# Attention and experts kernel: clipped terms of sigma on GpSimd, ranks, values and a memory round at other places

### What does this kernel compute?

```python
x = x + attn(layernorm(x)); x = x + ffn(layernorm(x))
# attn
q, k, v = x @ Wq.T, x @ Wk.T, x @ Wv.T          # q: 4 x 8 heads of 16, k and v: 8 heads of 16
probs = softmax(einsum('bsqhd,bthd->bqhst', qh, kh) * scale)
a_dot = einsum('bqhst,bthd->bsqhd', probs, vh)
sigma_q = elu(q.reshape(b, s, 4, 128))          # max(q, 0) + min(exp(q), 1) - 1
a_mem = sigma_q @ memory / (sigma_q @ memory_norm)
out = a_dot * (1 - w) + a_mem * w
# ffn: sigmoid router, top 4 of 16 experts (512 -> 2 x 192 -> 512), weighted sum, and a shared expert
```

### Which lines change?

The elu was: ScalarE takes exp(q), then relu(1 - exp(q)), then relu(q), and GpSimd subtracts. It becomes: ScalarE takes exp(q) alone, and GpSimd makes min(exp(q), 1) - 1 and max(q, 0) and adds them. The copy of q out of PSUM now waits for the sigma of the unit before, since GpSimd reads q. In the tables the v projection goes from place -3 to -7, the third memory round from 30 to 29, and the ranks from 17 to 16 for most units; their matmuls on TensorE stand between the value products for t=2 and t=3. The first unit keeps the old elu.

```diff
@@ -258,18 +258,25 @@
     APART_C = 12
     SOONER = {"residual": -18, "stats": (-12, -10), "norm": -8, "T": (-4, -3), "logits": -2, "router": -1, "best": 0,
               "chosen": 1, "rank": 4, "weights": 5, "slots": 6, "scatter": 7}
-    USUAL = {"residual": -10, "stats": (-4, 0), "norm": 0, "T": (4, 8), "logits": 9, "router": 12, "best": 13,
-             "chosen": 14, "rank": 17, "weights": 19, "slots": 23, "scatter": 24}
+    LAST = {"residual": -10, "stats": (-4, 0), "norm": 0, "T": (4, 8), "logits": 9, "router": 12, "best": 13,
+            "chosen": 14, "rank": 17, "weights": 19, "slots": 23, "scatter": 24}
+    USUAL = LAST | {"rank": 16}
 
     def places_of(c):
 
         if c == NU - 4:
             return USUAL | {"scatter": 25}
         if c == NU - 1:
-            return USUAL | {"stats": (-4, -4)}
+            return LAST | {"stats": (-4, -4)}
+        if c == NU - 2:
+            return LAST
         return SOONER if c == NU - 3 else USUAL
 
-    MEMORY_OF_1 = {23: 8, 28: 9, 30: 10, 31: 11}
+    def between_halves(place):
+
+        return place - 0.5
+
+    MEMORY_OF_1 = {23: 8, 28: 9, 29: 10, 31: 11}
     MEM_ROUNDS = [[(0, 0), (0, 1), (0, 2)], [(0, 3), (1, 0), (1, 1)], [(1, 2), (1, 3)]]
 
     def schedule(of_a, of_c, b):
...
@@ -513,12 +520,23 @@
                 pool.dma_start(dst[:, :, bass.ds((a % 2) * UT, UT)],
                                parts[h * DH:(h + 1) * DH].rearrange("p q s t -> p (q s) t")).then_inc(s_qk[qk_of(h)], 16)
 
+        def elu_of_0(j):
+
+            wait(s_eq1, (2, 1)[j])
+            wait(s_rl, (2, 1)[j])
+            of = slice(2 * j, 2 * j + 2)
+            pool.tensor_tensor(sig[:, of], sig[:, of], sg[:, of], ALU.subtract).then_inc(s_sig, 1)
+
         def elu(a, j):
 
+            wait(s_eq, 2 * a + (2, 1)[j])
+            wait(s_amp, MEM * a)
+            of = slice(2 * j, 2 * j + 2)
+            pool.tensor_scalar(sg[:, of], sg[:, of], 1.0, -1.0, ALU.min, ALU.add).then_inc(s_eq1, 1)
+            pool.tensor_scalar(sig[:, of], qf[:, of], 0.0, 0.0, ALU.max, ALU.add).then_inc(s_rl, 1)
             wait(s_eq1, 2 * a + (2, 1)[j])
             wait(s_rl, 2 * a + (2, 1)[j])
-            of = slice(2 * j, 2 * j + 2)
-            pool.tensor_tensor(sig[:, of], sig[:, of], sg[:, of], ALU.subtract).then_inc(s_sig, 1)
+            pool.tensor_tensor(sig[:, of], sig[:, of], sg[:, of], ALU.add).then_inc(s_sig, 1)
 
         def add_x(a):
 
...
@@ -605,8 +623,8 @@
             rstd(a, *FIRST_STATS[a][1:], s_mv, s_rst, s_rstd)
         for t in range(2):
             norm(2, t)
-        elu(0, 1)
-        elu(0, 0)
+        elu_of_0(1)
+        elu_of_0(0)
         clear_sums()
         elu(1, 1)
         elu(1, 0)
...
@@ -652,6 +670,9 @@
 
             def q_out(j):
                 act.wait_ge(s_proj, 4 * a + (4, 3)[j])
+                if a > 0:
+
+                    act.wait_ge(s_sig, 2 * a)
                 act.activation(qf[:, 2 * j:2 * j + 2], ps_misc[:, :].rearrange("p (q t) -> p q t", q=2),
                                ACT.Copy).then_inc(s_qf, 1)
 
...
@@ -662,21 +683,8 @@
                     act.wait_ge(s_sig, 2 * a)
                 act.activation(sg[:, 2 * j:2 * j + 2], qf[:, 2 * j:2 * j + 2], ACT.Exp).then_inc(s_eq, 1)
 
-            def below(j):
-
-                act.wait_ge(s_eq, 2 * a + (2, 1)[j])
-                act.activation(sg[:, 2 * j:2 * j + 2], sg[:, 2 * j:2 * j + 2], ACT.Relu, bias=1.0,
-                               scale=-1.0).then_inc(s_eq1, 1)
-
-            def relu_q(j):
-                if a > 0:
-
-                    act.wait_ge(s_amp, MEM * a)
-                act.activation(sig[:, 2 * j:2 * j + 2], qf[:, 2 * j:2 * j + 2], ACT.Relu).then_inc(s_rl, 1)
-
-            return {-12: [lambda: xnT_out(0)], -11: [lambda: xnT_out(1)], -3: [v_out], 1: [k_out], 7: [lambda: q_out(1)],
-                    7.5: [lambda: exp_q(1)], 8.5: [lambda: below(1)], 12: [lambda: relu_q(1)], 15: [lambda: q_out(0)],
-                    15.5: [lambda: exp_q(0)], 16.5: [lambda: below(0)], 20: [lambda: relu_q(0)]}
+            return {-12: [lambda: xnT_out(0)], -11: [lambda: xnT_out(1)], -7: [v_out], 1: [k_out], 7: [lambda: q_out(1)],
+                    7.5: [lambda: exp_q(1)], 15: [lambda: q_out(0)], 15.5: [lambda: exp_q(0)]}
 
         def of_c(c):
 
...
@@ -742,23 +750,13 @@
             act.wait_ge(s_parts, n)
             act.sem_inc(s_acf, 1)
 
-        def elu_of(a, j):
+        def elu_of_0(j):
             of = slice(2 * j, 2 * j + 2)
-            if a > 0:
-
-                act.wait_ge(s_sig, 2 * a)
-                act.sem_inc(s_acf, 1)
-            act.wait_ge(s_qf, 3 * a + (3, 2)[j])
+            act.wait_ge(s_qf, (3, 2)[j])
             act.activation(sg[:, of], qf[:, of], ACT.Exp).then_inc(s_eq, 1)
-            act.wait_ge(s_eq, 2 * a + (2, 1)[j])
+            act.wait_ge(s_eq, (2, 1)[j])
             act.activation(sg[:, of], sg[:, of], ACT.Relu, bias=1.0, scale=-1.0).then_inc(s_eq1, 1)
-
-        def relu_of(a, j):
-            if a > 0:
-
-                act.wait_ge(s_amp, MEM * a)
-                act.sem_inc(s_acf, 1)
-            act.activation(sig[:, 2 * j:2 * j + 2], qf[:, 2 * j:2 * j + 2], ACT.Relu).then_inc(s_rl, 1)
+            act.activation(sig[:, of], qf[:, of], ACT.Relu).then_inc(s_rl, 1)
 
         def front():
 
...
@@ -779,8 +777,7 @@
             xT_out(1)
             for j in (1, 0):
                 q_out(0, j)
-                elu_of(0, j)
-                relu_of(0, j)
+                elu_of_0(j)
             split_done(1)
             k_out(1)
             for j in (1, 0):
...
@@ -799,11 +796,11 @@
             split_done(4)
             for h in range(1, NH // 2):
                 act.dma_start(first_parts_to(1, h), first_parts_of(1, h)).then_inc(s_qkf[qk_of(h)], 16)
-            for j in (1, 0):
-                elu_of(1, j)
-            for j in (1, 0):
-                relu_of(1, j)
-            for task in unit2[-3]:
+            of_1 = of_a(1)
+            for p in (7.5, 15.5):
+                for task in of_1[p]:
+                    task()
+            for task in unit2[-7]:
                 task()
             for a in range(2):
                 for h in range(NH // 2, NH):
...
@@ -875,7 +872,7 @@
 
             later = 7 if a == 3 else 0
             return {-27 + later: [lambda: a_stats(0)], -26 + later: [lambda: a_stats(1)],
-                    23: [lambda: mem_out(0)], 28: [lambda: mem_out(1)], 30: [lambda: mem_out(2)]}
+                    23: [lambda: mem_out(0)], 28: [lambda: mem_out(1)], 29: [lambda: mem_out(2)]}
 
         def of_c(c):
 
...
@@ -1031,7 +1028,7 @@
             for a in range(2):
                 for chunk in range(2):
                     split(a, chunk)
-            for p in (23, 28, 30):
+            for p in (23, 28, 29):
                 for task in of_a(0)[p]:
                     task()
 
...
@@ -1114,10 +1111,10 @@
                 mm.then_inc(s_amp, 1)
                 set_free(s_am, MEM * a + n + 1)
 
-            return {-12: [lambda: a_T(0)], -11: [lambda: a_T(1)], -3: [a_v], -1: [lambda: a_k(0)], 1: [lambda: a_k(1)],
+            return {-12: [lambda: a_T(0)], -11: [lambda: a_T(1)], -7: [a_v], -1: [lambda: a_k(0)], 1: [lambda: a_k(1)],
                     5: [lambda: a_q(1, 0)], 6: [lambda: a_q(1, 1)], 7: [lambda: a_q(1, 2)],
                     13: [lambda: a_q(0, 0)], 14: [lambda: a_q(0, 1)], 15: [lambda: a_q(0, 2)],
-                    23: [lambda: a_mem(0)], 28: [lambda: a_mem(1)], 30: [lambda: a_mem(2)]}
+                    23: [lambda: a_mem(0)], 28: [lambda: a_mem(1)], 29: [lambda: a_mem(2)]}
 
         def of_c(c):
 
...
@@ -1151,7 +1148,7 @@
 
             at = places_of(c)
             return {at["T"][0]: [lambda: c_T(0)], at["T"][1]: [lambda: c_T(1)], at["logits"]: [c_logits],
-                    at["rank"]: [c_rank]}
+                    between_halves(at["rank"]) if c < NU - 3 else at["rank"]: [c_rank]}
 
         def body(b):
             at = schedule(of_a, of_c, b)
...
@@ -1219,8 +1216,9 @@
                         if runs(g, 2, NG + 2):
                             scores(g, k, s, (2 * half_ + 1,))
                         if p == 0 and runs(g, 3, NG + 3):
-                            for t in (2, 3):
-                                pv(g - 1, (k + 1) % 4, t, 4 * g - 12 + t)
+                            pv(g - 1, (k + 1) % 4, 2, 4 * g - 10)
+                            at(between_halves(8 * k))
+                            pv(g - 1, (k + 1) % 4, 3, 4 * g - 9)
                         if p == 4 and runs(g, 2, NG + 2):
                             for t in (0, 1):
                                 pv(g, (k + 2) % 4, t, 4 * g - 8 + t)
...
@@ -1271,7 +1269,7 @@
                 mm.then_inc(s_proj, 1)
             set_free(s_xnT, 1)
             pe.wait_ge(s_cst, 6)
-            for a, at in ((2, (-12, -11)), (0, (23, 28, 30)), (2, (-3, -1))):
+            for a, at in ((2, (-12, -11)), (0, (23, 28, 29)), (2, (-7, -1))):
                 for p in at:
```

(4 more changed lines are left out.)

### What did one profiled run look like?

One profiled execution on the slowest core, in us unless ns is written; L12 is line 12 of the kernel. 1 busy time (PEld: TensorE's weight loads), 2 busy tenths in 40 slices (PEclk: granted clock), 3 DMA queues, 4 the chain that ended last, 5 costly groups with the idle time before them and its releaser, 6 DMA issues.

```text
span 2042.5 us, 34932 instructions
## 1 busy us (share of the span) xinstructions
PE 1908.8 (93%) x9240; PEld 986.5 (48%) x9241; DVE 1030.3 (50%) x1989; ACT 983.8 (48%) x1919; POOL 924.5 (45%) x1131
## 2 busy tenths in 40 slices
PE   6799999989989999988988899999999999999996
PEld 5344444444444444444433354555555555555553
DVE  4667777767677677767777525122222212121212
ACT  3266776657567566755766643223233333233230
POOL 3522565666656566655534454133333333333333
PEclk9799999999999999989999999999999999999998
DMA  6413233433334353333334479677777777777789
GB/s 186 115 53 89 61 98 117 144 93 92 123 102 114 101 142 99 93 107 102 98 97 149 151 281 351 167 144 141 143 140 143 142 143 142 142 141 144 141 161 204
DMA packets 158487, 275.60 MB, mean 135 GB/s; under 512 B 28640, under 2 KB 64736, under 8 KB 155552
## 3 DMA queue, kind: packets, MB, share of 16 engines
q0 software_dynamic: 41392, 106.96, 25.7%
q1 hardware_dynamic: 108688, 147.61, 25.6%
q10 hardware_dynamic: 8288, 19.58, 2.7%
HBM read 143.55 MB, written 136.27 MB: 137 GB/s over the span
## 4 chain that ended last, share of the span: by engine, by line
PE 74%; DVE 10%; ACT 5%; DMA 4%; issue 3%; another core or an unknown queue 2%; SPq 1%; POOL 1%; DVEq 0%; POOLq 0%; ACTq 0%
PE ps_gu L1886 20%; PE ps_pv L1194 10%; PE ps_exp L1181 8%; PE ps_max L1167 8%; PE ps_y L1905 7%; DVE mx L957 6%; PE ps_y L1909 4%; PE ps_misc L1087 4%; PE ps_x L1865 3%; ACT prob L707 3%; PE ps_misc L1075 2%; PE ps_misc L1136 1%; PE ps_misc L1101 1%; DMA out<-yt 1%
## 5 line engine op out<-in xcount | busy, mean ns | idle before, releaser
L957 DVE TENSOR_REDUCE mx<-ps_max 128x2 f32<-128x1024 f32 x512 | 618.9, 1220 | 215.7 <-PE ps_max L1167 183.5
L707 ACT ACTIVATE prob<-ps_exp 128x512 f32<-128x512 f32 x1024 | 585.1, 598 | 217.7 <-PE ps_exp L1181 144.3
L1181 PE MATMUL ps_exp<-qs,ks 98*128 98x512 bf16 x1024 | 400.3, 393 | 29.3 <-ACT prob L707 21.0
L1886 PE MATMUL ps_gu<-wts_sb,xT 128*128 x1152 | 402.7, 493 | 0.3 <-issue 0.2
L1167 PE MATMUL ps_max<-ks,qs 96*128 96x512 bf16 x1024 | 318.2, 393 | 9.4 <-DMA ks<-qk_parts 5.1
L1582 POOL DMA_INDIRECT out<-yt,idx x72 | 112.3, 1560 | 470.1 <-ACT yt L1655 463.4
L1886 PEld LDWEIGHTS ps_gu<-wts_sb,xT 128*128 128x128 f32 x1152 | 207.3, 190 | 169.7 <-issue 55.2
L1759 DVE COPY hT<-ps_h 128x384 f32<-128x384 f32 x88 | 49.1, 557 | 469.5 <-PE ps_h L1895 391.2
L1194 PE MATMUL ps_pv<-prob,vs 128*32 128x512 f32 x2048 | 251.2, 609 | 0.0
L1645 ACT ACTIVATE gs<-ps_gu 128x192 f32<-128x192 f32 x176 | 58.2, 330 | 370.9 <-PE ps_gu L1886 331.0
L1181 PEld LDWEIGHTS ps_exp<-qs,ks 98*128 98x128 bf16 x1024 | 101.2, 99 | 211.1 <-ACT prob L707 87.5
(11 more groups left out here) (191 smaller groups left out, 2179.8 us busy)
## 6 DMA issues: line engine op xcount, KB each, us to landing
xt<-rows_by_expert SPq DMA_DIRECT2D x144, 264.5 KB
dnr_sb<-in_dnr SPq DMA_DIRECT2D x144, 128.0 KB
qk_parts<-parts POOLq DMA_DIRECT2D x112, 120.0 KB, 3.6
qs<-qk_parts SPq DMA_DIRECT2D x64, 192.0 KB, 3.0
wts_sb<-in_wts ACTq DMA_DIRECT2D x12, 1024.0 KB, 7.9
x_sb<-in_x SPq DMA_DIRECT2D x16, 512.0 KB, 4.5
qs<-qk_parts SPq DMA_DIRECT2D x64, 128.0 KB, 3.0
x_plus_memory<-am SPq DMA_DIRECT2D x16, 512.0 KB, 5.2
```

The lines of the kernel that those rows point to most:

```text
L707: act.activation(prob[:, s, q], ps_exp[:, q % 2], ACT.Exp, scale=SCALE).then_inc(s_exp, 1)
L957: dve.tensor_reduce(mx[:, k % 2, 4 * s + 2 * p:4 * s + 2 * p + 2], ps_max[:, p], AX_X, ALU.max).then_inc(s_maxd, 1)
L1181: pe.matmul(ps_exp[:, q % 2], ks[0:ROWS + MROWS, kk, s * P:(s + 1) * P], qs[0:ROWS + MROWS, kk, q], start=True, stop=True).then_inc(s_sc, 1)
L1886: mm = pe.matmul(ps_gu[:, i, 0:2 * I], xT[:, i, d], w, start=(d == 0), stop=(d == DC - 1))
```

### How fast was the old version?

| | before |
|---|---|
| time, median of 3 | 2029.34 us |
| profiled execution | 2044.31 us, span 2042.5 us |
| TensorE matmul busy | 1908.8 us (93%) |
| VectorE busy | 1030.3 us (50%) |
| ScalarE busy | 983.8 us (48%) |
| GpSimd busy | 924.5 us (45%) |
| granted TensorE clock, mean | 0.965 |

### What happened to the run time?

New time over old: 1.0326, so slower.

The changed kernel takes 2102.72 us (median of 10 runs, 2091.84 to 2105.38), the kernel before beside it 2033.5 us (2019.72 to 2046.36): a ratio of 1.0326, 95% interval 1.0294 to 1.0358. It is slower, by about 69 us.

The account below looks back on a forecast made before the run. It took TensorE, close to full in the attention stretch, as the bound, with only its waits winnable. A 20 us gain less 10 us of new waits on sigma left 10 net: 2019 us, range 2000 to 2038.

Parts of the forecast that it names:

- a clipped term is a pass like its copy of 128x512, 0.62 us: GpSimd's elu: each clip costs 0.62 us like the copy; two stand ahead of each 1.28 us sum.
- 1.4 had been forecast: Second half of sigma on GpSimd, behind splits and eight stores: the clips add 1.4 us there.
- The slack: Sigma ready at 507.82 us, TensorE's first load at 508.78: 0.96 us, read in one unit, taken for 14.
- not 10: TensorE's new waits on sigma, about 0.5 to 0.9 us in each of 14 units: 7 to 12 us, say 10, lost.
- where the wait would come: TensorE's first load from sigma waits, as GpSimd makes its second half behind splits and eight stores; about 0.5 us.
- 20 us for the moves and the relief of ScalarE: Gain in TensorE's attention-stretch waits from v's move, ScalarE's fewer passes and rank matmuls between value product halves: 20 us.
- the relief of ScalarE: ScalarE loses four passes per unit: 3 us of the 10.3 us that score matmuls wait for exponentials.
- the 8.8 us: Last memory round's wait for ScalarE to copy v out: 8.8 us, removed by moving v four places ahead.
- 6 of the 24.7: V projection's 24.7 us wait on the memory round's normalisation: only 6 gained, as the last memory round inherits the wait.
- The way in which it could end slower: GpSimd hands 2.5 us per unit to second normalisation and later waits: 2044 us; slower by over 1% 0.10.

Follow-up runs that it names:

- the moves alone: Kernel before with only v projection at -7, third memory round at 29, ranks half a step ahead, old elu kept: 2046.45 us, ratio 0.9974.

### Why was the prediction wrong?

The forecast was 2019 us, 2000 to 2038, most likely within 1%. The time was 2102.72 us, 3.3% over before.

**The main cause.** GpSimd's two clipping passes take 1.94 us each, and the second half of sigma, made behind eight stores in GpSimd's queue, comes too late for the memory matmuls. With those two passes alone changed, to a multiplication by 1 and an addition of 0 (the clipping is left out), a pass took 0.62 us and the kernel 2038.76 us, a ratio of 0.9946 to the one before. With the clips kept and the second half of sigma moved ahead of the stores, it took 2030.59 us, 0.9893.

**The step that failed: "a clipped term is a pass like its copy of 128x512, 0.62 us".** The price was carried over from an instruction of the same name and shape but with other operations (multiply by 1, add 0). The trace before held a second row of the same name, shape and float32 output, the first layernorm's subtraction and multiplication, at 2.07 us:

```profile
L476 POOL TENSOR_SCALAR xn<-x_sb,mv,rs 128x512 f32<-128x512 f32 x24 | 49.7, 2074 | 0.5
```

Two rows of one instruction form that differ threefold bar taking either as the price of a third; the range should have spanned both. Sigma comes 2 x 1.94 and 0.18 us for the semaphore between passes later, 4.06 us, where 1.4 had been forecast.

**The slack was read in one unit, and that unit was not the usual one.** The forecast let sigma be ready 0.96 us ahead of TensorE's first load from it in each of 14 units. In the kernel before it was 1.8 to 2.2 us in ten of them, 0.8 to 1.1 in three, and nothing in the first, which already waited 2.9 us. One of the ten:

```profile
649.19 1.28 POOL L521 TENSOR_TENSOR sig<-sig,sg 128x512 f32<-128x512 f32 x1
...
652.62 0.85 PEld L1112 LDWEIGHTS ps_misc<-mem_sb,sig 128*128 128x128 f32 x6
```

4.06 us less 2.15 of slack is a wait of 1.9 us, and this unit waits 1.84 us in the changed kernel. Over all 14 units, 4.06 us less each one's slack is 33.5 us; the waits on sigma grew by 33.3 us, from 2.9 to 36.2 over the whole program. With the forecast's 1.4 us the same sum gives about 3 us and not 10, as ten units would not have waited at all; with the copies in the clips' stead the waits on sigma between 100 and 1000 us were 5.2 us, 2.9 of which were there before. What the forecast did have right is where the wait would come: on the second half of sigma, behind GpSimd's splits and stores.

**The wait cost more than its length.** The forecast charged a wait with its own microseconds. The span grew by 51.1 us: 33.3 us more waiting on sigma, 15.1 us less of TensorE's other idle time, and 32.9 us in which the same matmuls took longer. After a wait of 2.84 us on sigma the granted clock was 0.50 for some 3 us, and a score matmul took 0.63 us instead of 0.38. Behind six other waits on sigma, of 1.84 to 3.21 us, it averaged 0.50 to 0.66 in the 2.5 us that began some 2 us behind the wait's end; with the moves alone, where that memory round doesn't wait from the second unit on, it stood at 1.00 at seven such places. Over 100 to 1000 us the mean clock fell from 0.96 to 0.92. The page TensorE: Matmul & The Clock Gate of the Trainium skill (What's actually happening) has this clock pass either half or all of its pulses; the trace agrees, with 0.50 behind the wait and 1.00 later.

**The net gain with quick passes came out near the forecast by luck.** The forecast took 20 us for the moves and the relief of ScalarE, 17 of it for the moves. The moves alone gained about 4 us (0.9974; 2046.45 beside 2050.19 us): the third memory round took over the wait of the v projection, as forecast, but at 37.6 us, more than the 24.7 us and the 8.8 us that went, where the forecast had counted on 6 of the 24.7 going. With the clips at the price that was forecast (the copies in their stead) the kernel was 11 us faster than before, where 10 had been forecast, but neither term of that net was as forecast: the waits on sigma grew by some 2 us and not 10, so the gain was 13 to 14 us and not 20. How it splits between ScalarE's relief and the rest, no run tells.

**The way in which it could end slower.** It was put on the work behind sigma: residual, slots and second layernorm, late one after the other, to 2044 us. That isn't what happened. With sigma ahead of the stores GpSimd was busy for 1042.0 us, as in the changed kernel (1038.7), and the kernel was 1.1% faster than before. Load was not the matter, the order of the queue was.

**What stays open.** The loss is 3.26% in one measurement and 2.34% in another; the changed kernel's time is the same in both and that of the kernel before isn't, and nothing here tells why. And 27.7 us of TensorE's waits on the product of the memory round fell to 4.7 us when sigma came early; that a first memory round on time also frees the later ones was not tried by itself, and against it stands that with the moves alone, where it is on time too, that wait was 37.6 us. In that kernel VectorE itself stood for 42.1 us ahead of the product, in waits whose releaser the profile doesn't name; with sigma early it was 20.8 us, and ScalarE's waits of this kind were 6.8 us instead of 55.9 in the changed kernel. Why they shrank is not known, and part of the 1.1% gain may be theirs. The loss of the changed kernel is not: with the copies in the clips' stead these waits were as long (VectorE 38.7 us) and the loss was gone.

### What carries over to other kernels?

Price an operation on GpSimd by a row with the same operations, not only the same instruction name and shape; where rows of one name differ threefold, take the dearest for the risk. Read the slack ahead of a deadline in every unit and not in one: here it was 1 us where it was read and 2 us in most others. Before work goes to an engine with idle time, look at what in its queue has a deadline and stands behind it: here the same work cost 2 to 3% behind eight stores and left a gain of 1% ahead of them. And a wait of a few microseconds on TensorE can be charged twice, as these were: once as idle time and once in the clock that follows.

### What did the runs show of the hardware?

GpSimd's tensor_scalar on 128x512 float32 took 0.62 us with a multiplication by 1 and an addition of 0, 1.94 us with min or max and add, and 2.07 us with subtract and multiply by a value per partition; the sum of two tiles took 1.26 us. The type of the output did not matter: the bf16 copy took 0.62 to 0.63 us, the float32 one 0.62. So a one-input pass can be dearer than a two-input one. The GPSIMD Engine Reference of the Trainium skill (4.1 Engine selection) calls one-input work on this engine roughly line-rate and two-input work about twice slower than VectorE. The sum at 1.26 us agrees with its second half, beside 0.69 us for VectorE's product of two tiles of that shape, one of them in PSUM. The copies agree with its first half, at 0.62 us beside 0.56 us for VectorE's copy of 128x384 out of PSUM; the clips at 1.94 us don't, and the measurement decides.

TensorE's granted clock stood at 0.50, the 1.2 GHz level, right behind a wait of 2.84 us and was at 1.00 again some 4 us later; with sigma made ahead of the stores the mean over 100 to 1000 us was 0.97, in the changed kernel 0.92.
